# A decoder layer on eight cores: constants written by GpSimd, tokens in a transfer per batch, the rope table issued behind the first copy, the first scores inside a projection

## The chip, the cores and the metric

The program runs on the 8 cores of one Trainium2 chip, which share no data. 16 batches of 128 tokens are divided among them, two per core. Each core has TensorE (matrix products, PE in the profile), VectorE (DVE), ScalarE (ACT), GpSimd (POOL) and SyncE (SP), which here only issues transfers. The time is device microseconds of the slowest core, median of several runs.

## The reference

One decoder layer in float32, width 256, three blocks with a layer norm ahead of each and a residual behind it: self-attention with 32 query heads, 8 key heads of 64, rotary embedding, a mask and a sink per head; a cross-attention on latents of width 64 in 16 heads; a mixture of 8 experts with the best 2. What the change touches is the first block:

```
x = x + attn(layernorm(x))
q, k, v = split(layernorm(x) @ W_qkv)                  # 2048, 512, 512 columns
q, k = rope(q, cos, sin), rope(k, cos, sin)
s = q @ k.T / sqrt(64)
mask = (q_pos >= k_pos) & (q_pos < k_pos + 64)
s = where(mask, -inf, s)
w = softmax(concat([s, sink]))[..., :-1]
x = x + (w @ v) @ W_out
```

In the expert block the triangle `tri` breaks ties between two equal router values.

## The kernel before

The order of work is written out by hand, engine by engine, and semaphores tie the engines together. The unit of the self-attention is one of SU = 4 groups of 8 heads per batch (`scores`, `peaks`, `exponentials`, `normalise`, `turn_weights`, `weigh_values`, `project_out`, each with the number of the unit n).

**Start.** SyncE (from line 366) issues x for both batches in one transfer of 256 KB, the first 512 KB chunk of W_qkv in two halves, chunk 1, the mask (64 KB), the sinks (16 KB), chunks 2 to 5, and then the weights of the cross-attention's folding (`wqr_sb`, `wkcq_sb`), of the output and the small tables, with the triangle `tri_sb` last among these. ScalarE issues the identity (64 KB, line 1358) and the rope table (32 KB, line 1359) on its own queue before its first instruction. GpSimd fills `no_mask` with zero (line 1546), then waits for mask and sinks, places the sinks (line 1520), and casts chunks 4 and 5 (`high_half`, line 1516).

**Norm.** VectorE (`first_norms`) takes the statistics of both batches (line 843), aggregates (864), subtracts the mean (850), and then works out the inverse root by steps. TensorE transposes the centred tokens (`turn_norm`, line 409, through the identity) and ScalarE copies them (`take_tokens`, line 1234) into `xn_whole`.

**Projections.** Batch 0 has six (k, q0 to q3, v), one chunk of W_qkv each (`project`, line 454), into two PSUM banks in turn. Each is two products over the halves c = 0 and 1 of the width. Behind each, ScalarE copies the unrotated half of every head (`take_plain`, line 1255), VectorE multiplies the rest by the rope table (`rotate`, line 937) and adds (`add_rotated`, line 948), TensorE transposes (`turn_qk`, line 409), and ScalarE copies into `q_t` or `k_t` (`take_qk`, lines 1261 and 1266). Between these, ScalarE and VectorE split each chunk into a high and a low half for batch 1 (`split`, lines 1229 and 914). `scores` (489) reads `q_t`; `peaks` (968) reads the scores, mask and sinks; the next scores wait for the peaks before them. `fold_queries` (562) multiplies cross-attention weights with each other and needs `wqr_sb` and `wkcq_sb`.

**Banks.** Transpositions share two PSUM banks in the order of the list TURNS; each waits until the result two places before it has been read.

The order on TensorE around the change is

```
turn_norm(0); project k; project q0; turn_qk k; project q1; turn_qk q0
scores(0); turn_qk q1; project q2; project q3; scores(1)
turn_qk q2; turn_norm(1); project v; fold_queries(0); scores(2)
```

Of the kernel before, what the change touches and what calls it, by code (L numbers as in the profile page):

```python
# [24 lines left out]
ALU = mybir.AluOpType  # L25
# [5 lines left out]
NB = BATCHES // NCORES  # L31
P = 128
# [33 lines left out]
TURNS = [("ln", 0), ("k", 0), ("q0", 0), ("q1", 0), ("q2", 0), ("ln", 1), ("q3", 0), ("p0", 0), ("p1", 0),  # L66
# [12 lines left out]
def decoder_layer(nc, x, ctx, wqkv, wout, sink, wqr_t, wkr_t, wkcq_t, wq, wkckv, wo_t, router, norm_w,  # L79
                  experts, ident, mask, rope, rope_c, tri, out):  # L80
    with ExitStack() as stack:
# [104 lines left out]
        ld_x, ld_const, ld_ident, ld_ctx = sem("ld_x"), sem("ld_const"), sem("ld_ident"), sem("ld_ctx")  # L186
# [166 lines left out]
        def _(sp):  # L353
# [12 lines left out]
            sp.dma_start(X[:], x.rearrange("b s d -> s b d")).then_inc(ld_x, 16)  # L366
# [4 lines left out]
            sp.dma_start(mask_sb[:], mask).then_inc(ld_const, 16)  # L371
            sp.dma_start(sink_sb[:], sink.partition_broadcast(P)).then_inc(ld_const, 16)
            load_chunk(2, wqkv[:, 2])
            for k in range(3, NPROJ):
                load_chunk(k, wqkv[:, k])
# [7 lines left out]
            for dst, src in ((router_sb, router), (norm_sb, norm_w), (tri_sb, tri)):  # L383
                sp.dma_start(dst[:], src).then_inc(ld_ffn, 16)
# [22 lines left out]
        def _(pe):  # L407
# [32 lines left out]
            def project(b, what):  # L440
                seq = PROJ.index(what)
                wait_proj_bank(pe, "proj", b, seq)
                if b == 0:
# [7 lines left out]
                    for c in range(DC):  # L451
                        if seq == 0 and c == 1:
                            pe.wait_ge(*loaded)
                        last = nc.tensor.matmul(proj_bank("proj", b, seq)[:], xn_whole[:, c, :], chunk[:, c, :],  # L454
# [246 lines left out]
            pe.wait_ge(ld_ident, 16)  # L701
# [7 lines left out]
            scores(0)  # L709
            turn_qk(0, "q1")  # L710
            project(0, "q2")
            project(0, "q3")
            scores(1)
            turn_qk(0, "q2")
            turn_norm(1)
# [100 lines left out]
        def _(dve):  # L816
# [41 lines left out]
            def first_norms():  # L858

                for b in range(NB):  # L860
                    statistics(b, b)
                dve.wait_ge(stats, NB)
                for b in range(NB):
                    last = nc.vector.bn_aggr(ln_mv[:, b, :], ln_st[:, b, :])
                yield from then(last)
                for b in range(NB):
                    center_tokens(b, b)
# [160 lines left out]
            def router_weights():  # L1028

                dve.wait_ge(ld_ffn, 16 * 3)  # L1030
# [84 lines left out]
            dve.wait_ge(ld_x, 16)  # L1115
            weave(first_norms())
            dve.wait_ge(ld_rope, 16)
            split(0)
# [6 lines left out]
            add_rotated(0, "q1")  # L1125
            split(2)
            dve.wait_ge(ld_const, 16 * 2)
            peaks(0)
# [515 lines left out]
```

## Time and profile before

| | us |
|---|---|
| median of 3 runs | 144.24 |
| lowest and highest | 143.12, 146.45 |
| the profiled execution's own time | 143.25 |
| its span on the slowest core (core 0) | 141.4 |
| spans of the other seven cores | 138.6 to 139.6 |

| engine, core 0 | busy us | share |
|---|---|---|
| TensorE | 128.6 | 91% |
| TensorE weight loads | 95.4 | 67% |
| VectorE | 98.3 | 70% |
| ScalarE | 96.1 | 68% |
| GpSimd | 64.7 | 46% |

A span runs from the first to the last instruction of a core. An instruction row gives its start, its length, the engine, the line of the kernel, what it writes and reads, and in brackets how long the engine stood idle before it and what ended that. Several instructions of a kind in a row are one row; its length then reaches from the first start to the last end.

### The profile page before, as it was taken

Reading aid. Unit: us, or ns where it says so; the run is one execution under the profiler, and the core shown is the slowest. Engines: PE = TensorE matmul, PEld = TensorE weight load, DVE = VectorE, ACT = ScalarE, POOL = GpSimd, SP = SyncE. Lnnn points to the kernel's source line nnn. Section 1 sums busy time; section 2 is a strip of 40 time slices with the busy share of each in tenths; the row PEclk is TensorE's granted clock in tenths of the full one; section 3 lists DMA queues with packets and bytes.
Section 4 is the critical chain, followed back from the end, with each engine's and each line's share of the span. In section 5 each row is a group of like instructions: output and inputs, shape, how many; then the busy total and the mean of one; then the engine's idle time right before and its main releaser. Section 6 shows DMA issues by size and latency. Waiting matters only on the chain.

```text
span 141.4 us, 2991 instructions; the slowest of 8 cores (138.6 to 141.4 us)
## 1 busy us (share of the span) xinstructions
PE 128.6 (91%) x942; PEld 95.4 (67%) x942; DVE 98.3 (70%) x428; ACT 96.1 (68%) x302; POOL 64.7 (46%) x87
## 2 busy tenths in 40 slices
PE   0179869999999999999999999999999999989992
PEld 0024354698769687786969696775979767778892
DVE  0727799998596965647699260884885969489771
ACT  4124647999969688879959799689475494634430
POOL 1002220424999774995959699913205040330000
DMA  5799999993089997999100000000000000000011
GB/s 118 143 276 314 289 234 249 216 359 137 0 264 223 292 374 251 265 290 367 63 5 0 0 5 0 0 2 0 5 2 0 0 0 0 5 2 0 0 39 39
DMA packets 5696, 17.07 MB, mean 121 GB/s; under 512 B 1488, under 2 KB 2384, under 8 KB 5200
## 3 DMA queue, kind: packets, MB, share of 16 engines
q1 hardware_dynamic: 5392, 16.77, 40.9%
q8 instruction: 8, 0.13, 0.4%
q10 hardware_dynamic: 288, 0.10, 0.3%
q14 instruction: 8, 0.07, 0.2%
HBM read 16.61 MB, written 0.26 MB: 119 GB/s over the span
## 4 chain that ended last, share of the span: by engine, by line
PE 79%; DVE 9%; DMA 5%; ACT 3%; issue 2%; SPq 0%; DVEq 0%; ACTq 0%
PE turn_ps L409 13%; PE score_ps L489 9%; PE proj_ps L454 8%; PE pv_ps L527 8%; PE y_ps L416 5%; PE y_ps L426 5%; PE y_ps L418 5%; DMA stage<-in_wqkv 5%; PE proj_ps L622 4%; PE proj_ps L416 3%; PE proj_ps L607 3%; PE proj_ps L562 3%; PE proj_ps L426 3%; PE proj_ps L585 2%; PE proj_ps L422 2%
## 5 line engine op out<-in xcount | busy, mean ns | idle before, releaser
L1289 ACT ACTIVATE probs<-probs,neg_peak 128x129 f32<-128x129 f32 (+1 forms) x96 | 37.3, 394 | 1.5 <-DVE neg_peak L968 1.4
L1488 POOL TENSOR_TENSOR probs<-probs,inv_sum 128x1024 f32<-128x1024 f32 (+2 forms) x16 | 23.0, 1446 | 25.3 <-DVE inv_sum L984 25.2
L1289 ACT ACTIVATION_READ_ACCUMULATOR probs<-probs,neg_peak 128x1 f32 x96 | 18.4, 192 | 0.0
L968 DVE CUSTOM_DVE_ANT_0 probs<-score_ps,mask_sb,probs 128x128 f32<-128x128 f32 x64 | 18.2, 346 | 0.0
L1509 POOL TENSOR_TENSOR big_w_lo<-stage,big_w_hi 128x256 fp32r<-128x256 f32 x24 | 16.8, 736 | 2.9 <-ACT big_w_hi L1229 2.9
L409 PE MATMUL turn_ps<-ident_sb,probs 128*128 128x128 f32 x112 | 16.2, 277 | 0.3 <-POOL probs L1528 0.2
L409 PEld LDWEIGHTS turn_ps<-ident_sb,probs 128*128 128x128 f32 x112 | 12.6, 141 | 5.1 <-issue 2.4
L454 PE MATMUL proj_ps<-stage,xn_whole 128*128 128x512 f32 x24 | 14.1, 736 | 1.5 <-DMA stage<-in_wqkv 1.5
L489 PE MATMUL score_ps<-k_t,q_t 64*128 64x128 f32 x192 | 13.9, 285 | 0.7 <-ACT q_t L1266 0.7
L489 PEld LDWEIGHTS score_ps<-k_t,q_t 64*128 64x128 f32 x192 | 11.6, 187 | 3.7 <-issue 2.0
L914 DVE TENSOR_TENSOR head_out_lo<-pv_ps,head_out_hi 128x512 fp32r<-128x512 f32 x12 | 8.2, 687 | 7.4 <-ACT head_out_hi L1309 7.4
L1229 ACT ACTIVATE big_w_hi<-stage 128x1024 fp32r<-128x1024 f32 x10 | 10.3, 1052 | 2.9 <-DMA stage<-in_wqkv 2.9
L1509 POOL TENSOR_TENSOR wout_lo<-stage,wout_hi 128x256 fp32r<-128x256 f32 x16 | 11.2, 732 | 2.0 <-ACT wout_hi L1229 2.0
L1309 ACT ACTIVATE head_out_hi<-pv_ps 128x512 fp32r<-128x512 f32 x12 | 7.1, 594 | 6.6 <-PE pv_ps L527 6.6
L454 PEld LDWEIGHTS proj_ps<-stage,xn_whole 128*128 128x128 f32 x24 | 5.1, 233 | 7.7 <-issue 6.4
L914 DVE TENSOR_TENSOR big_w_lo<-stage,big_w_hi 128x1024 fp32r<-128x1024 f32 x6 | 8.1, 1366 | 2.8 <-ACT big_w_hi L1229 2.8
L937 DVE SCALAR_TENSOR_TENSOR rot<-proj_ps,ln_also,rope_sb 128x256 f32<-128x256 f32 x16 | 7.0, 476 | 4.3 <-ACT roped L1255 4.3
L1498 POOL TENSOR_TENSOR roped<-rot 128x128 f32<-128x128 f32 x12 | 6.2, 541 | 7.1 <-DVE rot L937 7.1
L1303 ACT ACTIVATE probs_t<-turn_ps 128x512 f32<-128x512 f32 x11 | 6.6, 596 | 3.7 <-PE turn_ps L409 3.7
L416 PE MATMUL y_ps<-wout_hi,head_out_hi 128*128 128x256 f32 x32 | 8.6, 302 | 0.0
L527 PE MATMUL pv_ps<-probs_t,v_n 128*64 128x512 f32 x32 | 8.6, 614 | 0.0
L418 PE MATMUL y_ps<-wout_lo,head_out_hi 128*128 128x256 f32 x32 | 7.9, 279 | 0.0
(159 smaller groups left out, 298.1 us busy)
## 6 DMA issues: line engine op xcount, KB each, us to landing
stage<-in_experts SPq DMA_DIRECT2D x6, 512.0 KB, 12.8
stage<-in_wqkv SPq DMA_DIRECT2D x5, 512.0 KB, 9.4
stage<-in_wout SPq DMA_DIRECT2D x4, 512.0 KB, 11.1
wq_sb<-in_wq SPq DMA_DIRECT2D x2, 1024.0 KB, 6.8
wo_sb<-in_wo_t SPq DMA_DIRECT2D x1, 2048.0 KB, 15.4
wkcq_sb<-in_wkcq_t SPq DMA_DIRECT2D x2, 768.0 KB, 18.3
wqr_sb<-in_wqr_t SPq DMA_DIRECT2D x1, 768.0 KB, 14.3
stage<-in_wqkv SPq DMA_DIRECT2D x2, 256.0 KB, 7.1
```

The costliest lines, as they stand in the source:

```text
L409: return nc.tensor.transpose(dst, src, ident_sb[:])
L416: nc.tensor.matmul(ps, left[0], right[0], start=start and i == 0, stop=False)
L418: nc.tensor.matmul(ps, left[0], right[1], start=False, stop=False)
L426: last = nc.tensor.matmul(ps, left[1], right[0], start=False, stop=stop and i == len(pairs) - 1)
L454: last = nc.tensor.matmul(proj_bank("proj", b, seq)[:], xn_whole[:, c, :], chunk[:, c, :], start=c == 0, stop=c == DC - 1)
L489: last = nc.tensor.matmul(score_ps[j][:, m * P:(m + 1) * P], queries_of(n)[rows_j, m, :], k_t[b][rows_j, u, :], start=True, stop=True)
L527: last = nc.tensor.matmul(pv_ps[j * HD:(j + 1) * HD, :], values, probs_t[j][:], start=True, stop=True)
L914: return nc.vector.tensor_tensor(dst, whole, hi.bitcast(F32), ALU.subtract)
L968: last = nc.vector.tensor_tensor_reduce(out=rows[buf][:, h, 1:P + 1], in0=score_ps[half][:, i * P:(i + 1) * P], in1=(mask_sb if masked els ...
L1289: last = nc.scalar.activation(rows[buf][:, h, 0:count], rows[buf][:, h, 1:1 + count], ACT.Exp, bias=neg_peak[:, buf, h:h + 1], scale=-1.0, ...
L1488: last = nc.gpsimd.tensor_tensor(probs[n % 4][:, part, :], probs[n % 4][:, part, :], inv_sum[:, n % 4, part][:, :, None].to_broadcast([P, ...
L1509: last = nc.gpsimd.tensor_tensor(lo[:, cols], landing(k)[0][:, cols], hi[:, cols].bitcast(F32), ALU.subtract)
```

## The change

- GpSimd writes the identity, the mask and the triangle with selects on `no_mask`; their three transfers go.
- x comes in one transfer per batch: batch 0 on SyncE's queue, batch 1 on ScalarE's, each with its own semaphore. VectorE takes statistics, aggregate and centring of batch 0 before those of batch 1.
- The rope table's transfer is issued by ScalarE behind the first copy of turned tokens. VectorE waits for it behind the low half of chunk 0.
- The sinks are issued behind chunk 2.
- On TensorE the q2 projection starts before the first scores, which run between its two halves. The transposition of batch 1's tokens goes ahead of that of q2.
- On VectorE the first peaks go ahead of the low half of chunk 2.

```diff
-TURNS = [("ln", 0), ("k", 0), ("q0", 0), ("q1", 0), ("q2", 0), ("ln", 1), ("q3", 0), ("p0", 0), ("p1", 0),
+TURNS = [("ln", 0), ("k", 0), ("q0", 0), ("q1", 0), ("ln", 1), ("q2", 0), ("q3", 0), ("p0", 0), ("p1", 0),
...
-            sp.dma_start(X[:], x.rearrange("b s d -> s b d")).then_inc(ld_x, 16)
+            sp.dma_start(X[:, 0, :], x[0]).then_inc(ld_x[0], 16)
...
             load_chunk(1, wqkv[:, 1])
-            sp.dma_start(mask_sb[:], mask).then_inc(ld_const, 16)
-            sp.dma_start(sink_sb[:], sink.partition_broadcast(P)).then_inc(ld_const, 16)
             load_chunk(2, wqkv[:, 2])
+            sp.dma_start(sink_sb[:], sink.partition_broadcast(P)).then_inc(ld_sink, 16)
...
-            for dst, src in ((router_sb, router), (norm_sb, norm_w), (tri_sb, tri)):
+            for dst, src in ((router_sb, router), (norm_sb, norm_w)):
...
+                        if c == 1:
+                            between()
                         last = nc.tensor.matmul(proj_bank("proj", b, seq)[:], xn_whole[:, c, :], chunk[:, c, :],
...
-            pe.wait_ge(ld_ident, 16)
+            pe.wait_ge(ident_made, 1)
...
             turn_qk(0, "q0")
-            scores(0)
+            project(0, "q2", lambda: scores(0))
             turn_qk(0, "q1")
-            project(0, "q2")
             project(0, "q3")
             scores(1)
+            turn_norm(1)
             turn_qk(0, "q2")
-            turn_norm(1)
             project(0, "v")
...
                 for b in range(NB):
+                    dve.wait_ge(ld_x[b], 16)
                     statistics(b, b)
-                dve.wait_ge(stats, NB)
-                for b in range(NB):
-                    last = nc.vector.bn_aggr(ln_mv[:, b, :], ln_st[:, b, :])
-                yield from then(last)
-                for b in range(NB):
+                    dve.wait_ge(stats, b + 1)
+                    yield from then(nc.vector.bn_aggr(ln_mv[:, b, :], ln_st[:, b, :]))
                     center_tokens(b, b)
...
             weave(first_norms())
+            split(0)
             dve.wait_ge(ld_rope, 16)
-            split(0)
             rotate(0, "k")
...
             add_rotated(0, "q1")
+            dve.wait_ge(mask_made, 2)
+            dve.wait_ge(tri_made, 1)
+            peaks(0)
             split(2)
-            dve.wait_ge(ld_const, 16 * 2)
-            peaks(0)
...
-            nc.scalar.dma_start(ident_sb[:], ident).then_inc(ld_ident, 16)
-            nc.scalar.dma_start(rope_sb[:], rope).then_inc(ld_rope, 16)
+            nc.scalar.dma_start(X[:, 1, :], x[1]).then_inc(ld_x[1], 16)
             act.wait_ge(zeroed, 1)
             nc.scalar.activation(table_keeper[:], no_mask[:, 0:1], ACT.Exp)
             take_tokens(0)
+            nc.scalar.dma_start(rope_sb[:], rope).then_inc(ld_rope, 16)
             split(0)
...
+            take_tokens(1)
             take_qk(0, "q2")
-            take_tokens(1)
...
+            def constants():
+
+                nc.gpsimd.affine_select(out=mask_sb[:], in_=no_mask[:], pattern=[[1, P]], compare_op=ALU.is_gt,
+                                        fill=MASKED, base=0, channel_multiplier=-1).then_inc(mask_made, 1)
+                pool.wait_ge(mask_made, 1)
+                nc.gpsimd.affine_select(out=mask_sb[:], in_=mask_sb[:], pattern=[[1, P]], compare_op=ALU.is_gt,
+                                        fill=0.0, base=64, channel_multiplier=-1).then_inc(mask_made, 1)
+                nc.gpsimd.affine_select(out=tri_sb[:], in_=no_mask[:, 0:64].rearrange("p (i j) -> p i j", i=8),
+                                        pattern=[[-1, 8], [1, 8]], compare_op=ALU.is_ge, fill=1.0, base=0,
+                                        channel_multiplier=0).then_inc(tri_made, 1)
+
             nc.gpsimd.memset(no_mask[:], 0.0).then_inc(zeroed, 1)
-            pool.wait_ge(ld_const, 16 * 2)
+            pool.wait_ge(zeroed, 1)
+            nc.gpsimd.affine_select(out=ident_sb[:], in_=no_mask[:], pattern=[[1, P]], compare_op=ALU.not_equal,
+                                    fill=1.0, base=0, channel_multiplier=-1).then_inc(ident_made, 1)
+            constants()
+            pool.wait_ge(ld_sink, 16)
             for u in range(SU):
                 place_sinks(u)
```

## Rows read from the trace of the kernel before

**Rows 1.** Each core's span and mean granted TensorE clock

```profile
core 0: 141.4 us, clock 1.000
...
core 3: 138.6 us, clock 1.000
...
core 5: 139.6 us, clock 1.000
```

**Rows 2.** The chain of work that ended last, core 0, by engine

```profile
PE 79%; DVE 9%; DMA 5%; ACT 3%; issue 2%; SPq 0%; DVEq 0%; ACTq 0%
```

**Rows 3.** TensorE in order of time, core 0 (start, length, instruction, idle before)

```profile
7.79 6.78 PE L454 MATMUL proj_ps<-stage,xn_whole 128*128 128x512 f32 x8 [1.50 <-DMA stage<-in_wqkv]
14.41 0.60 PE L409 MATMUL turn_ps<-ident_sb,roped 128*128 128x128 f32 x4
...
17.39 0.66 PE L409 MATMUL turn_ps<-ident_sb,roped 128*128 128x128 f32 x4 [0.66 <-DVE roped L948]
18.73 1.16 PE L489 MATMUL score_ps<-k_t,q_t 64*128 64x128 f32 x16 [0.69 <-ACT q_t L1266]
20.44 0.66 PE L409 MATMUL turn_ps<-ident_sb,roped 128*128 128x128 f32 x4 [0.54 <-DVE roped L948]
...
24.46 1.16 PE L489 MATMUL score_ps<-k_t,q_t 64*128 64x128 f32 x16
25.55 0.66 PE L409 MATMUL turn_ps<-ident_sb,roped 128*128 128x128 f32 x4
...
28.07 1.97 PE L562 MATMUL proj_ps<-wkcq_sb,wqr_sb 96*64 96x128 f32 x32
```

**Rows 4.** The same view of the folding on core 3, then core 5

```profile
25.26 1.97 PE L562 MATMUL proj_ps<-wkcq_sb,wqr_sb 96*64 96x128 f32 x32
...
26.15 1.97 PE L562 MATMUL proj_ps<-wkcq_sb,wqr_sb 96*64 96x128 f32 x32 [0.33 <-DMA wkcq_sb<-in_wkcq_t]
```

**Rows 5.** TensorE's weight loads in order of time, core 0

```profile
9.62 0.50 PEld L454 LDWEIGHTS proj_ps<-stage,xn_whole 128*128 128x128 f32 x2 [1.35 <-DMA stage<-in_wqkv]
```

**Rows 6.** Instructions on the chunks, core 0, to 22 us: count, ns min/median/max

```profile
L454 PE MATMUL proj_ps<-stage,xn_whole x15: 592/595/1207, 7.8 to 21.8; 128*128 128x512 f32 x15
```

**Rows 7.** Stretches, core 0: busy PE, PEld, DVE, ACT, POOL, PEclk, DMA share, GB/s

```profile
4.00:5.00 1.00, 0.00 (x0) 0.00 (x0) 0.90 (x4) 0.00 (x0) 0.00 (x0) 1.00 0.53 77
...
6.00:7.00 1.00, 0.30 (x2) 0.00 (x0) 0.89 (x7) 0.38 (x1) 0.00 (x0) 1.00 0.98 228
```

**Rows 8.** Transfers issued in 0 to 20 us, core 0: size, us to landing

```profile
wqr_sb<-in_wqr_t SPq DMA_DIRECT2D x1, 768.0 KB, 14.3
...
ident_sb<-in_ident ACTq DMA_DIRECT2D x1, 64.0 KB, 3.1
...
rope_sb<-in_rope ACTq DMA_DIRECT2D x1, 32.0 KB, 6.7
```

**Rows 9.** VectorE in order of time, core 0

```profile
4.07 0.75 DVE L843 BATCH_NORM_STATS2 ln_st<-X 128x6 f32<-128x256 f32 x2 [4.07 <-DMA X<-in_x]
...
12.24 0.88 DVE L937 SCALAR_TENSOR_TENSOR rot<-proj_ps,ln_rs,rope_sb 128x256 f32<-128x256 f32 x2 [0.19 <-ACT roped L1255]
...
16.03 1.31 DVE L948 TENSOR_TENSOR roped<-rot 128x128 f32<-128x128 f32 x2
...
20.31 1.21 DVE L914 TENSOR_TENSOR big_w_lo<-stage,big_w_hi 128x1024 fp32r<-128x1024 f32 x1
...
23.92 0.88 DVE L937 SCALAR_TENSOR_TENSOR rot<-proj_ps,ln_also,rope_sb 128x256 f32<-128x256 f32 x2 [0.22 <-ACT roped L1255]
24.83 0.49 DVE L948 TENSOR_TENSOR roped<-rot 128x128 f32<-128x128 f32 x2
```

**Rows 10.** GpSimd in order of time, core 0

```profile
0.72 0.20 POOL L1546 MEMSET no_mask<- 128x128 f32 x1 [0.29 <-POOLq L1629]
...
15.95 1.04 POOL L1516 CAST big_w_hi<-stage 128x1024 fp32r<-128x1024 f32 x1 [3.21 <-DMA stage<-in_wqkv]
```

**Rows 11.** The rope table's transfer on core 1

```profile
rope_sb<-in_rope ACTq DMA_DIRECT2D x1, 32.0 KB, 4.1
```

More of the change, by code:

```diff
@@ L183, in decoder_layer @@
         y_ps = bank("y_ps")
-        ld_x, ld_const, ld_ident, ld_ctx = sem("ld_x"), sem("ld_const"), sem("ld_ident"), sem("ld_ctx")
+        ld_x = [sem(f"ld_x{b}") for b in range(NB)]
+        ld_sink, ld_ctx = sem("ld_sink"), sem("ld_ctx")
+        ident_made, mask_made, tri_made = sem("ident_made"), sem("mask_made"), sem("tri_made")
         ld_rope = sem("ld_rope")
@@ L438, in turn_norm, with project @@
                 last.then_inc(ln_turned, 1)
-            def project(b, what):
+            def project(b, what, between=nothing):
                 seq = PROJ.index(what)
@@ L1028, in router_weights @@
             def router_weights():
-                dve.wait_ge(ld_ffn, 16 * 3)
+                dve.wait_ge(ld_ffn, 16 * 2)
                 for c in range(DC):
@@ L1114, in _ @@
             dve.wait_ge(zeroed, 1)
-            dve.wait_ge(ld_x, 16)
             weave(first_norms())
+            split(0)
             dve.wait_ge(ld_rope, 16)
-            split(0)
             rotate(0, "k")
```

## The prediction

> **What bounds the kernel now.** I began with the span of each core [rows 1]: the slowest, core 0, takes 141.4 us, the others 138.6 to 139.6. The chain that ended last [rows 2] is TensorE for 79%. So I asked where TensorE is not yet saturated, and read its instructions in order of time on core 0 [rows 3]. Up to 28.07 us there are gaps: 1.50 us for the first weights, 0.66 and 0.54 us for rotated heads, and 0.69 us for the copy that the first scores read. Behind the folding of the cross-attention queries (line 562) TensorE runs almost without a pause. Cores 3 and 5 [rows 4] start that folding at 25.26 and 26.15 us. Taken from their spans this leaves 113.34 and 113.45 us; core 0 leaves 141.4 - 28.07 = 113.33. So what follows that point is the same length on a fast core and on the slowest, and a gain ahead of it reaches the end one for one. The metric is the slowest core; the whole question is when core 0 reaches this folding.
>
> **Core 0 before that point.** Its first half chunk of weights lets the k projection start at 7.79 us [rows 3]; the second half is loaded into the array only at 9.62, after 1.35 us of waiting for its transfer [rows 5]. A projection's matmul takes 1,207 ns at most and 595 ns in the median [rows 6]: the early ones run at about half speed, the 1.2 GHz level against 2.4, although the windows print a clock of 1.00 throughout [rows 7]. Then VectorE is the slower partner: from the q0 addition at 16.03 to the first peaks it pauses for nothing [rows 9], and TensorE waits for its q0 and q1 additions at 17.39 and 20.44.
>
> **The change, part by part.**
>
> *Bytes ahead of the weights.* The identity (64 KB, 3.1 us to landing) leaves and the rope table (32 KB, 6.7 us) goes behind the first token copy [rows 8]; both shared the DMA engines with x and the first weights. x stays 256 KB. So 96 KB less stand before the second weight half. In 6 to 7 us core 0 moved 228 GB/s, in 4 to 5 us 77 [rows 7]: 96 KB are 0.43 us at the first rate, 1.28 us at the second. I take 0.43, as the end of the wait lies on the side of the higher rate. The lower bound is 0: the trough at 4 to 5 us may be set by something other than the bytes. The second half's wait also hides whatever happens to the first half.
>
> *Tokens per batch.* Batch 0's statistics begin with its own 128 KB. In front of the transposition one of two statistics goes (0.75 us for two, so 0.38) [rows 9]; the transposition could begin at some 5.2 us instead of 5.64. Batch 1 rides on ScalarE's queue at the same time, so the first 128 KB need not land sooner. This lies wholly beside the weights: on core 0 TensorE waits for them at 7.79 anyway. Cost and gain: 0; where the weights are earlier than the tokens the gain is up to 0.4 on the first half only. VectorE's own chain to the scales grows by one aggregate wait, about 0.2 us around 8 us, and nothing reads it before the k projection ends after 11 us.
> The Trainium skill, "DMA: Bandwidth & Descriptors", Issuing engines are not separate DMA queues, says that transfers started by different engines run on the same 16 DMA engines and interleave, so a second issuer saves only issue time; by it the split of x brings nothing but the earlier statistics, which is the 0 taken here.
>
> *Constants on GpSimd.* Three selects of 128x128 and one of 128x64. The trace has no select. Below, the fill of 128x128 takes 0.20 us; above, the cast of 128x1024 takes 1.04 [rows 10]. After the fill ends at 0.92 the identity is there between 1.1 and 2.0, the rest by 1.7 to 5.1. TensorE reads the identity at 5.2 or later; mask and triangle are read after 18 us. I take 0.5 each, all done by 3, before VectorE begins; at 1.04 the last would lie beside the centring, still inside the wait for weights. Cost 0. If the cover went, the whole of the excess would go onto the first transposition.
> A GpSimd instruction can hold VectorE up: the q0 addition at 16.03 took 1.31 us beside the cast at 15.95 [rows 9, 10]. The Trainium skill, "SBUF — State Buffer", Who interferes with whom, has the rule behind it: a VectorE operation with two SBUF inputs and a GpSimd operation that reads SBUF exclude each other for a whole instruction. By it the selects would delay VectorE only if they reached its additions, so the sum stays as it is.
>
> *Mask, triangle and sinks.* The mask's 64 KB leave SyncE's queue ahead of chunk 2, the sinks move one 512 KB chunk back. Each later chunk comes (96 + 64 - 32) KB = 128 KB sooner, since the rope table now lies ahead of them: 0.57 us at 228 GB/s. The sinks were placed while GpSimd had nothing else; a chunk of 512 KB later (2.2 us) they are still placed before its cast at 15.95 and the first peaks at 21.5. Cost 0. The triangle was the last small transfer of its batch in the queue; nothing waits for what stands behind it: 0.
>
> *Rope behind the first copy.* TensorE's transposition ended 1.50 us before 7.79, at 6.29 [rows 3]; now 5.85, and with a copy of some 0.4 us ScalarE issues the table at 6.3. Its next work waits for weights, so the issue is free. To landing it took 6.7 us on core 0 and 4.1 on core 1 [rows 8, 11]: 10.4 to 13.0 us. Its reader, the k rotation, started at 12.24 [rows 9] and would now want it at 11.8. I take landing in time (the identity and x that it shared with are gone), with 1.2 us late at the upper end. Behind it are all of VectorE's rotations, and TensorE's k transposition.
>
> *First scores inside the q2 projection, first peaks before chunk 2's low half.* Two projections and the q1 transposition lie between 20.44 and 24.46 [rows 3]: less 0.5 for the transposition, 1.76 each, 0.88 a half. On the old times: q0's transposition ends at 18.05; the q2 half to 18.9 fills the 0.69 us gap; scores (1.1) to 20.0; other half to 20.9, which covers the 0.54 gap; q1's transposition to 21.4, q3 to 23.1, second scores to 24.2, then the norm transposition (0.22). VectorE: its q1 addition ends at 20.4, peaks take from 21.5 to 23.7, so 2.2 us [rows 9], and end at 22.6, in time for the second scores; low half to 23.8, q2 rotation and addition (0.88 and 0.49) to 25.2. So the q2 transposition goes at 25.25 instead of 25.55, with the norm one already done, 0.2 us. TensorE could have been a full 1.2 us ahead, but VectorE's unchanged total gives back 0.7. Gain 0.3 + 0.2 = 0.5. The bank order that moves with it makes the q3 transposition wait for VectorE's low half of batch 1's tokens, made after q3's rotation and the second peaks: 25.2 + 0.9 + 2.2 + 0.5 = 28.8. TensorE has v (1.76), the folding (1.97) and the third scores (1.1) ahead of it: 25.75 + 4.8 = 30.6. The margin is 1.8 us, cost 0.
>
> *Sum for core 0.* 0.43 + 0.5 = 0.93, rounded to 0.95 as a peaks start that no longer waits adds a little. Folding at 27.1, span 140.45. The profiled execution took 143.25 for a span of 141.4, so 1.85 lie around it: 142.3. The median shown is 144.24, 1.0 above that execution, so I forecast 144.24 - 0.95 = 143.3. On the fast cores the fold's own weights bind soon: core 5 already waited 0.33 us for them [rows 4], and those come only 0.57 sooner; they are not the slowest and don't set the time.
>
> **The rivals.**
> - *The bytes don't move the weights* (0.15). For it: the trough of 77 GB/s with a DMA share of only 0.53 [rows 7], so the engines weren't full. Against: the share is 0.98 from 6 us on. Only 0.5 is gained: 143.7.
> - *Core 0 stops being a straggler* (0.16). Its folding is 1.92 us behind core 5's, half of it the half-speed matmuls and half late weights. If both go, core 5 is the slowest: 26.15 - 0.5 + 113.45 + 1.85 = 140.95, 2.3 less than 143.25, so 141.9; with the collision of 16.03 gone too, 141.3. For it: core 0 started least favourably. Against: with core 5 as the slowest the time before would be 139.6 + 1.85 = 141.45, and all three timed runs (143.12 to 146.45) lie above that, so some core is late each time.
> - *The rope table is late a little* (0.10): landing at 13.0, 1.2 late. The k addition was done at 13.64 and its transposition came at 14.41 behind TensorE's q0 [rows 3, 9], which absorbs 0.7 to 0.8: 0.4 lost, 143.7.
> - *The rope table queues behind the weights* (0.04), the other side. A transfer issued at 7.6 on SyncE's queue took 14.3 us [rows 8]; at that price the table lands at 20.6, 8.8 late. Less 0.75 of slack and 0.95 gained it is 7.1 us slower: 151.3. It cancels the gain from a landing at 13.5 on and decides for slower by 2% from 16.4 on. For it: the DMA engines are full then. Against: it has a queue of its own, and on that queue 6.7 us was the worst on this core beside 768 KB of x and weights.
> The Trainium skill, "DMA: Bandwidth & Descriptors", Queues, rings and completion order, has each DMA engine take turns between its queues packet by packet, which would let the table pass the backlog; no row of the trace has a small transfer on this queue beside a backlog of the other alone.
> - *The sum as worked out* (0.55): 143.3.
>
> **Numbers.** Likeliest 143.3. The range goes down to a straggler cured in part (141.6) and up to a rope table 1 us late with a median at the upper end (144.8). 2% are 2.9 us, about what a measurement can tell from no change here; only a cured straggler with its collision gone reaches it below (0.08), only the queued table above (0.04); within 2% 0.88.
>
> **What would show it.** Right: on the slowest core the second load of the k projection near 9.2; no gap before the first scores; the k rotation released by ScalarE; q2's transposition released by VectorE's addition; span less the start of the folding still 113.4. Wrong: a VectorE wait for the rope table ahead of the k rotation, an identity made after 5 us, or a second load still at 9.6. What would make the forecast wrong most easily is which core straggles, and by how much.

## The result and the profile after

The changed kernel takes 147.21 us (median of 4 runs, 146.62 to 147.45), the kernel before, timed beside it, 143.84. The ratio is 1.0245, 95% interval 1.0181 to 1.0309: slower by 1.8 to 3.1%, where 143.3 us was forecast, with a chance of 0.88 for a change within 2%. A program on all eight cores is in a slower state in some executions; every ratio compares executions outside that state, while a time in us is the median of all, so the times need not divide to the ratios.

The spans of the cores come first, as in [rows 1]:

```profile
core: us from the first to the last instruction, mean granted TensorE clock
core 0: 140.5 us, clock 1.000
core 1: 143.9 us, clock 0.988
core 2: 141.1 us, clock 0.998
core 3: 143.2 us, clock 0.988
core 4: 144.4 us, clock 0.986
core 5: 143.4 us, clock 0.987
core 6: 144.0 us, clock 0.988
core 7: 145.5 us, clock 0.977
```

Core 0, the slowest before, is now the fastest and even 0.9 us better than it was. Six others take 143 to 146, and just those show a granted clock below 0.99. The two cores above 0.99 are the two fastest.

The page of core 7 shows the loss in two places: the clock in 40 slices of 3.6 us, and the chain that ended last, by engine and by line.

```profile
PEclk9999758999999999999999999999999999999999
...
PE 74%; DVE 11%; DMA 8%; ACT 2%; issue 2%; DVEq 0%; ACTq 0%
PE turn_ps L410 13%; PE score_ps L492 8%; PE pv_ps L530 8%; DMA rope_sb<-in_rope 6%; PE y_ps L417 5%; PE y_ps L427 5%; PE y_ps L419 5%; PE proj_ps L457 4%; PE proj_ps L625 4%; PE proj_ps L417 3%; PE proj_ps L610 3%; PE proj_ps L565 3%; PE proj_ps L427 3%; DMA X<-in_x 2%; PE proj_ps L588 2%; PE proj_ps L423 2%
```

TensorE falls from 79% of the chain [rows 2] to 74%, and the rope table's transfer alone has 6% of the span, some 8.7 us. The clock dips in the fifth to seventh slice, between 14.5 and 25.5 us. So next comes that stretch, in order of time: first VectorE on core 7.

```profile
10.76 1.23 DVE L914 TENSOR_TENSOR big_w_lo<-stage,big_w_hi 128x1024 fp32r<-128x1024 f32 x1 [2.13 <-ACT big_w_hi L1229]
15.09 0.88 DVE L937 SCALAR_TENSOR_TENSOR rot<-proj_ps,ln_rs,rope_sb 128x256 f32<-128x256 f32 x2 [3.11 <-DMA rope_sb<-in_rope]
16.00 1.33 DVE L948 TENSOR_TENSOR roped<-rot 128x128 f32<-128x128 f32 x2
```

The k rotation, released by ScalarE at 12.24 in [rows 9], now waits 3.11 us for the rope table. On the eight cores it starts between 13.70 and 16.12. On core 7 it comes so late that the k addition meets GpSimd's cast (16.09) and takes 1.33 us instead of 0.49: the collision that [rows 9, 10] showed for q0 is now on k's path. TensorE on core 7, from the projections to the folding:

```profile
9.62 4.41 PE L457 MATMUL proj_ps<-stage,xn_whole 128*128 128x512 f32 x6 [0.88 <-DMA stage<-in_wqkv]
17.39 1.12 PE L410 MATMUL turn_ps<-ident_sb,roped 128*128 128x128 f32 x4 [3.36 <-DVE roped L948]
18.30 3.62 PE L457 MATMUL proj_ps<-stage,xn_whole 128*128 128x512 f32 x4
...
32.21 1.97 PE L565 MATMUL proj_ps<-wkcq_sb,wqr_sb 96*64 96x128 f32 x32
```

And the same on core 0:

```profile
8.87 3.55 PE L457 MATMUL proj_ps<-stage,xn_whole 128*128 128x512 f32 x6 [0.22 <-DMA stage<-in_wqkv]
15.16 0.66 PE L410 MATMUL turn_ps<-ident_sb,roped 128*128 128x128 f32 x4 [2.74 <-DVE roped L948]
15.65 1.88 PE L457 MATMUL proj_ps<-stage,xn_whole 128*128 128x512 f32 x4
...
18.76 1.16 PE L492 MATMUL score_ps<-k_t,q_t 64*128 64x128 f32 x16
...
24.91 0.66 PE L410 MATMUL turn_ps<-ident_sb,roped 128*128 128x128 f32 x4 [0.31 <-DVE roped L948]
...
27.22 1.97 PE L565 MATMUL proj_ps<-wkcq_sb,wqr_sb 96*64 96x128 f32 x32
```

Two things are to be seen. TensorE stands still ahead of the k transposition for 3.36 and 2.74 us (1.06 to 5.12 over the cores), since it has nothing to do between the q0 projection and the rotated k. And the q1 projection behind it takes 3.62 us on core 7 and 1.88 on core 0. The windows of core 7 name the reason (the clock stands behind POOL):

```profile
14.00:16.00 2.00, 0.03 (x1) 0.00 (x0) 0.88 (x2) 0.47 (x1) 0.19 (x1) 1.00 1.14 355
16.00:18.00 2.00, 0.61 (x3) 0.61 (x4) 2.00 (x4) 0.00 (x0) 1.10 (x1) 0.56 0.98 225
18.00:20.00 2.00, 2.00 (x5) 0.97 (x4) 1.97 (x4) 1.46 (x2) 1.07 (x1) 0.50 1.00 205
```

TensorE was busy for 0.03 us of the window from 14 to 16, and the granted clock goes to 0.56 and 0.50 of full speed, the 1.2 GHz level, and is still at 0.50 in the window from 20 to 22 us. On core 0 it is 1.00 in each of these windows. So a late table can cost twice: the wait, and a slower restart (on six of the eight cores, as the distances in the last experiment show). Both end ahead of the folding, and what follows that is unchanged: 145.5 - 32.21 = 113.3 us on core 7, 140.5 - 27.22 = 113.3 on core 0, as before.

The landing itself, in the table of transfers (issue to landing): core 0, and core 4, the worst.

```profile
rope_sb<-in_rope ACTq DMA_DIRECT2D x1, 32.0 KB, 8.2
```

```profile
rope_sb<-in_rope ACTq DMA_DIRECT2D x1, 32.0 KB, 10.9
```

The eight cores have 8.2 to 10.9 us; before, issued at the start, 4.1 to 7.0 ([rows 8, 11] are two of them).

### The profile page after: what moved, and what is told of

The parts are those of the page before. It is cut to its first block, busy times and chain, and to the rows that moved or that the text cites. A ratio compares the mean times of both kernels' runs of the same rounds, so it can differ in the third digit from the quotient of the medians.

```text
span 145.5 us, 2998 instructions; the slowest of 8 cores (140.5 to 145.5 us)
## 1 busy us (share of the span) xinstructions
PE 131.2 (90%) x942; PEld 96.6 (66%) x942; DVE 98.6 (68%) x428; ACT 96.1 (66%) x302; POOL 65.7 (45%) x91
## 4 chain that ended last, share of the span: by engine, by line
PE 74%; DVE 11%; DMA 8%; ACT 2%; issue 2%; DVEq 0%; ACTq 0%
PE turn_ps L410 13%; PE score_ps L492 8%; PE pv_ps L530 8%; DMA rope_sb<-in_rope 6%; PE y_ps L417 5%; PE y_ps L427 5%; PE y_ps L419 5%; PE proj_ps L457 4%; PE proj_ps L625 4%; PE proj_ps L417 3%; PE proj_ps L610 3%; PE proj_ps L565 3%; PE proj_ps L427 3%; DMA X<-in_x 2%; PE proj_ps L588 2%; PE proj_ps L423 2%
## 5 line engine op out<-in xcount | busy, mean ns | idle before, releaser
L457 PE MATMUL proj_ps<-stage,xn_whole 128*128 128x512 f32 x24 | 16.3, 806 | 1.4 <-DMA stage<-in_wqkv 0.9
L492 PEld LDWEIGHTS score_ps<-k_t,q_t 64*128 64x128 f32 x192 | 11.6, 187 | 3.7 <-issue 2.0
L1509 POOL TENSOR_TENSOR wout_lo<-stage,wout_hi 128x256 fp32r<-128x256 f32 x16 | 12.2, 795 | 1.8 <-ACT wout_hi L1229 1.8
L410 PE MATMUL turn_ps<-ident_sb,roped 128*128 128x128 f32 x40 | 7.3, 311 | 4.0 <-DVE roped L948 3.7
L1498 POOL TENSOR_TENSOR roped<-rot 128x128 f32<-128x128 f32 x12 | 5.3, 459 | 12.0 <-DVE rot L937 12.0
L410 PEld LDWEIGHTS turn_ps<-ident_sb,roped 128*128 128x128 f32 x40 | 5.1, 157 | 8.2 <-DVE roped L948 4.7
L457 PEld LDWEIGHTS proj_ps<-stage,xn_whole 128*128 128x128 f32 x24 | 5.6, 263 | 7.4 <-issue 3.9
L914 DVE TENSOR_TENSOR big_w_lo<-stage,big_w_hi 128x1024 fp32r<-128x1024 f32 x6 | 8.7, 1457 | 2.1 <-ACT big_w_hi L1229 2.1
## 6 DMA issues: line engine op xcount, KB each, us to landing
stage<-in_wqkv SPq DMA_DIRECT2D x5, 512.0 KB, 10.4
```

What stands on the lines that cost most here:

```text
L410: return nc.tensor.transpose(dst, src, ident_sb[:])
L492: last = nc.tensor.matmul(score_ps[j][:, m * P:(m + 1) * P], queries_of(n)[rows_j, m, :], k_t[b][rows_j, u, :], start=True, stop=True)
L914: return nc.vector.tensor_tensor(dst, whole, hi.bitcast(F32), ALU.subtract)
L1509: last = nc.gpsimd.tensor_tensor(lo[:, cols], landing(k)[0][:, cols], hi[:, cols].bitcast(F32), ALU.subtract)
```

## The experiments

Each is timed against the kernel before on the same chip, which took 143.24 us beside the four from "rope table at the start" to "constants and tokens alone", 143.31 beside the three kernels with one run each and the one with the table behind the activation, 142.66 beside "TensorE kept busy" and "half way", and 142.59 beside "first". Where three rounds or more were run, the ratio has a 95% interval. "Folding" is the start of the cross-attention folding (line 565, 562 before), mean over the cores and slowest core, from the profiled execution.

| kernel | us | ratio to before | rope table, issue to landing | folding, mean / slowest |
|---|---|---|---|---|
| before | 143.84 | | 4.1 to 7.0 | 26.2 / 28.1 |
| changed | 147.21 | 1.0245 [1.0181, 1.0309] | 8.2 to 10.9 | 30.0 / 32.2 |
| rope table at the start | 142.99 | 0.998 [0.9938, 1.0022] | 3.5 to 6.2 | 26.7 / 27.9 |
| before, rope table late | 149.03 | 1.0385 [1.0316, 1.0455] | 7.9 to 9.9 | 30.6 / 33.3 |
| before, new order alone | 143.15 | 0.996 [0.9921, 1.0] | 4.1 to 6.8 | 25.9 / 26.6 |
| constants and tokens alone | 143.71 | 0.9982 [0.9933, 1.0031] | 3.7 to 5.8 | 26.3 / 28.0 |
| rope table from GpSimd's queue | 143.93 | one run | 6.7 to 7.8 | 26.8 / 28.9 |
| chunk 2 held back | 144.59 | one run | 3.0 to 4.3 | 28.3 / 29.5 |
| rope table in two halves | 146.22 | one run | 6.8 to 7.5, and 7.5 to 9.0 | 29.8 / 31.2 |
| rope table behind the activation | 142.84 | 1.0016 [0.9963, 1.0068] | 3.5 to 5.7 | 26.0 / 27.7 |
| TensorE kept busy | 144.46 | 1.0116 [1.0049, 1.0184] | 7.9 to 9.3 | 28.0 / 29.6 |
| rope table half way | 142.77 | 1.0018 [0.9976, 1.0059] | 8.0 to 9.8 | 26.2 / 27.4 |
| rope table first | 143.04 | 1.0023 [0.9985, 1.0061] | 2.4 to 3.1 | |

**Undo the one move.** The changed kernel with the table issued at the start, behind batch 1's x:

```diff
             nc.scalar.dma_start(X[:, 1, :], x[1]).then_inc(ld_x[1], 16)
+            nc.scalar.dma_start(rope_sb[:], rope).then_inc(ld_rope, 16)
...
             take_tokens(0)
-            nc.scalar.dma_start(rope_sb[:], rope).then_inc(ld_rope, 16)
             split(0)
```

> The changed kernel with one line moved: the rope table is issued by ScalarE at the start again, right behind batch 1 of x. Theory (the table, issued at 5.5 us, waits behind the weights already queued and holds VectorE's k rotation): no wait for the table any more, time 142.3 to 143.4, about 1 us under the kernel before. Rival A (the new order of scores and peaks costs the time): still 146 or more. Rival B (the selects, or x in two transfers, cost it): still 146 or more.

Measured: 142.99 us, ratio 0.998. The table lands 3.5 to 6.2 us after its issue, and the whole loss is gone. On core 3, its slowest, VectorE's k rotation waits for ScalarE again:

```profile
12.38 0.88 DVE L937 SCALAR_TENSOR_TENSOR rot<-proj_ps,ln_rs,rope_sb 128x256 f32<-128x256 f32 x2 [0.33 <-ACT roped L1255]
```

**Do only that move.** The kernel before, with nothing changed but the place of the table (VectorE's wait for it goes behind its first weight split, as in the changed kernel):

```diff
-            nc.scalar.dma_start(rope_sb[:], rope).then_inc(ld_rope, 16)
...
             take_tokens(0)
+            nc.scalar.dma_start(rope_sb[:], rope).then_inc(ld_rope, 16)
```

> The kernel before with only the rope table moved behind the first copy of turned tokens (and VectorE's wait for it behind chunk 0's low half). Theory: all of the loss and more, since none of the gains is there: 147 to 149, the table 8 to 11 us from issue to landing. Rivals A and B: 143 to 144.5, as before.

Measured: 149.03 us, ratio 1.0385. The move alone makes the kernel slower, and by more than the whole change did. What the other 1.4% are has not been taken apart; the table was issued at 6.2 to 6.8 us here, against 5.2 to 6.2 in the changed kernel. On its slowest core, core 6, are all three signs, the wait, the collision with the cast (1.33 us) and the half-speed projection: first VectorE, then TensorE.

```profile
16.22 0.88 DVE L937 SCALAR_TENSOR_TENSOR rot<-proj_ps,ln_rs,rope_sb 128x256 f32<-128x256 f32 x2 [5.77 <-DMA rope_sb<-in_rope]
17.13 1.33 DVE L948 TENSOR_TENSOR roped<-rot 128x128 f32<-128x128 f32 x2
```

```profile
18.52 1.11 PE L409 MATMUL turn_ps<-ident_sb,roped 128*128 128x128 f32 x4 [5.84 <-DVE roped L948]
19.42 3.62 PE L454 MATMUL proj_ps<-stage,xn_whole 128*128 128x512 f32 x4
```

**The other parts.** First the kernel before with only the new order (scores inside the q2 projection, peaks ahead of chunk 2's low half, and, not printed here, batch 1's tokens turned ahead of q2 with the order of the banks):

```diff
-            scores(0)
+            project(0, "q2", lambda: scores(0))
             turn_qk(0, "q1")
-            project(0, "q2")
...
-            split(2)
             peaks(0)
+            split(2)
```

> The kernel before with only the new order (first scores inside the q2 projection, batch 1's token transposition ahead of q2's, first peaks ahead of chunk 2's low half). Theory: 0.3 to 0.5 us faster than before, the folding 0.3 to 0.5 us sooner. Rival A: 2 to 3.5 us slower.

Measured: 143.15 us, ratio 0.996 with an interval that ends at 1.0. Then the rest alone: the changed kernel with the table at the start and the old order, of which the main lines are

```diff
+            nc.scalar.dma_start(rope_sb[:], rope).then_inc(ld_rope, 16)
...
-            project(0, "q2", lambda: scores(0))
+            scores(0)
             turn_qk(0, "q1")
+            project(0, "q2")
```

> The changed kernel with the rope table issued at the start and the old order of scores and peaks: what is left are the constants on GpSimd, x per batch and the sinks behind chunk 2. Theory: 0.4 to 0.6 us faster than before, the second half of the first chunk some 0.4 us sooner. Rival B: 2 to 3.5 us slower.

Measured: 143.71 us, 0.9982. Neither part is clear of no change. Constants, tokens, bytes and order together, in the four kernels that have them all and an earlier table (0.998, 1.0016, 1.0018, 1.0023), are worth nothing that these runs resolve.

**Why the table lands late.** Three runs change what else the DMA engines hold. First another queue: GpSimd issues the table, at about the same moment.

```diff
-            nc.scalar.dma_start(rope_sb[:], rope).then_inc(ld_rope, 16)
...
+            pool.wait_ge(ln_turned, 1)
+            nc.gpsimd.dma_start(rope_sb[:], rope).then_inc(ld_rope, 16)
```

> The changed kernel with the rope table issued from GpSimd's queue when TensorE has turned the first tokens, at about 5 us, so at the same time and backlog as in the changed kernel. If the DMA engines' backlog holds it, whichever queue it comes by: 8 us or more again, 146 to 148. If ScalarE's and SyncE's queues hold each other up ahead of the engines: under 5 us to landing, 142.5 to 143.5.

Measured, in one execution: 143.93 us; issue to landing 6.7 to 7.8 us. VectorE still waits for the table on every core, up to 4.27 us on core 5:

```profile
13.76 0.88 DVE L937 SCALAR_TENSOR_TENSOR rot<-proj_ps,ln_rs,rope_sb 128x256 f32<-128x256 f32 x2 [4.27 <-DMA rope_sb<-in_rope]
```

So another queue gives back some two microseconds (7.2 us in the mean against 9.3), and not the delay. Both expectations missed: the latency lies between them, and so does the time, nearer to the lower. Next the backlog itself: SyncE issues chunk 2 only when the table has landed.

```diff
             load_chunk(1, wqkv[:, 1])
+            sp.wait_ge(ld_rope, 16)
             load_chunk(2, wqkv[:, 2])
```

> The changed kernel with SyncE waiting for the rope table before it issues chunk 2 and all behind it, so that at the table's issue only chunks 0 and 1 are in the queue. Backlog theory: the table lands in 3 to 5 us instead of 8 to 11 and no longer holds VectorE; later chunks come later, so the time may stay above 144. If the 256-byte rows are slow in themselves: still 8 us or more.

Measured, in one execution: 144.59 us; issue to landing 3.0 to 4.3 us from the same late issue, 5.78 on core 0. VectorE waits for ScalarE again, and the wait has gone to the weights of q1 and q2, as these rows of core 0 say (VectorE, then TensorE):

```profile
10.61 0.87 DVE L938 SCALAR_TENSOR_TENSOR rot<-proj_ps,ln_rs,rope_sb 128x256 f32<-128x256 f32 x2 [0.85 <-ACT roped L1256]
```

```profile
16.90 1.10 PE L458 MATMUL proj_ps<-stage,xn_whole 128*128 128x512 f32 x2 [1.54 <-DMA stage<-in_wqkv]
```

The late issue is harmless by itself; what SyncE has queued beyond chunk 1 makes it late. Then the table in two transfers, of partitions 0 to 63 and 64 to 127, with VectorE waiting for both:

```diff
-            nc.scalar.dma_start(rope_sb[:], rope).then_inc(ld_rope, 16)
+            nc.scalar.dma_start(rope_sb[0:64], rope[0:64]).then_inc(ld_rope, 16)
+            nc.scalar.dma_start(rope_sb[64:128], rope[64:128]).then_inc(ld_rope, 16)
```

> The changed kernel with the late rope table in two transfers of 64 partitions each, one behind the other. If each row of the table takes turns with rows of the weights, the first half lands in about half the time of the whole (4 to 5 us) and the second at 8 to 11. If the table waits as a whole for what was issued before it, both land within about 1 us of each other at 8 to 11. Time as for the changed kernel, 146 to 148.

Measured, in one execution: 146.22 us. On core 4 the halves are issued at 5.43 and 5.99 and take 7.4 and 8.8 us; over the cores the first half takes 6.8 to 7.5 us and the second 7.5 to 9.0. That is neither half the time of the whole nor two landings within 1 us: some 0.6 us between the issues become 1.3 to 2.7 us between the landings. Half the size takes 2.2 us less in the mean than the whole (7.1 against 9.3), and on cores 0 and 2 it lands ahead of chunk 2, so size may have a part in the delay; but the second half, for which VectorE waits, lands at 13.5 to 15.1, about as late as the whole table.

**When the table is issued.** A first attempt at a middle point placed it behind ScalarE's first activation (the one that draws its function table in):

```diff
             nc.scalar.activation(table_keeper[:], no_mask[:, 0:1], ACT.Exp)
+            nc.scalar.dma_start(rope_sb[:], rope).then_inc(ld_rope, 16)
             take_tokens(0)
-            nc.scalar.dma_start(rope_sb[:], rope).then_inc(ld_rope, 16)
```

> The changed kernel with the rope table issued by ScalarE at about 2.7 us, behind its table load and ahead of the first copy. If the table waits for what SyncE's queue holds when it is issued, the latency lies between that at the start (4 to 6 us) and that behind the copy (8 to 11): 6 to 8 us, landing at 9 to 10.5, just ahead of its reader; time 142.5 to 144. If the latency belongs to ScalarE's queue once weights flow, whatever the moment, it lands at 11 to 13: 144.5 to 146.

Measured: 142.84 us, 1.0016. It doesn't answer its question, since the transfer went out at 1.28 us, ahead of the activation that stands before it in the program. ScalarE on core 0 (ACTq is its sequencer, which issues transfers):

```profile
1.22 1.28 ACT L1360 ACT_TABLE_LOAD   x1 [1.22 <-PEq L1644]
1.28 0.39 ACTq L1361 DMA_DIRECT2D rope_sb<-in_rope  x1
2.51 0.20 ACT L1360 ACTIVATE table_keeper<-no_mask 128x1 f32<-128x1 f32 x1
```

The sequencer had no wait to hold it, so it ran ahead of the engine. The second attempt puts a wait there, for batch 0's x:

```diff
             nc.scalar.activation(table_keeper[:], no_mask[:, 0:1], ACT.Exp)
+            act.wait_ge(ld_x[0], 16)
+            nc.scalar.dma_start(rope_sb[:], rope).then_inc(ld_rope, 16)
             take_tokens(0)
-            nc.scalar.dma_start(rope_sb[:], rope).then_inc(ld_rope, 16)
```

> The changed kernel with the rope table issued by ScalarE when batch 0's x has landed (near 3.7 us) instead of behind the first token copy (near 5.7 us). By then SyncE has queued the wide gamma row and about a chunk and a half of weights less than at 5.7. Theory (the landing is set by the weights that SyncE has queued by the moment of the issue): a latency of 5 to 8 us, between the 3.5 to 6 of an issue at the start and the 8 to 11 of the changed kernel; landing at 9 to 11.5, VectorE waits for the table for less than 1 us on most cores, the slowest folding at 27 to 29, time 142.8 to 144.8. Rival (any issue behind the start meets the full backlog): a latency of 8 to 11 us here too, landing at 12 to 14.5, folding at 28 to 31, time 145 to 147.

Measured: 142.77 us, 1.0018, at the lower edge of the theory's range in time, but not by its numbers: latency, landing and wait all missed. The table is issued at 3.50 on core 0 and takes 8.4 us, as long as from 5.52; the landing comes 1.8 us earlier because the issue does. The rival had the latency and missed the time. On core 0:

```profile
3.50 0.36 ACTq L1362 DMA_DIRECT2D rope_sb<-in_rope  x1
```

```profile
11.91 0.88 DVE L937 SCALAR_TENSOR_TENSOR rot<-proj_ps,ln_rs,rope_sb 128x256 f32<-128x256 f32 x2 [1.45 <-DMA rope_sb<-in_rope]
```

VectorE waits here too, but a rotation at 11.91 is no later than the 12.24 of before, and six of eight have theirs by 12.16. A landing near 12 is just in time; the changed kernel's 13.7 to 16.1 isn't.

Last the table as the very first transfer of ScalarE's queue:

```diff
+            nc.scalar.dma_start(rope_sb[:], rope).then_inc(ld_rope, 16)
             nc.scalar.dma_start(X[:, 1, :], x[1]).then_inc(ld_x[1], 16)
```

> The changed kernel with the rope table as the very first transfer of ScalarE's queue, ahead of batch 1's x. Theory (a small transfer lands behind what was queued when it was issued): almost nothing is queued, so the table lands 2 to 4 us after its issue, before 5 us, and VectorE never waits for it. Batch 1's x lands up to 0.2 us later, which nothing reads before the second transposition. The time is that of the kernel with the table behind batch 1's x within 0.5 %: 142.3 to 143.3, ratio to the kernel before 0.993 to 1.003. It could be better than both by the order of the scores (0.5 us) if the slowest core is not late for another reason. Rival (the rest of the change costs something by itself which the early table hid): ratio above 1.005.

Measured: 143.04 us, 1.0023, landing 2.4 to 3.1 us after the issue, and no core waits for it. Its folding is left out of the table, as cores 1 and 5 of the profiled execution waited 3.3 and 2.9 us for the weights of the folding.

**What the table queues behind.** Landing is issue plus latency, so the table can be set beside the weight chunks of the same core. In the changed kernel on core 4 the table was issued at 5.16 and landed at 16.1. Chunk 3, issued at 3.59 as the last one ahead of it, took

```profile
stage<-in_wqkv SPq DMA_DIRECT2D x1, 512.0 KB, 12.2
```

and landed at 15.8. The same sums for six pairs of kernel and core, in us:

| kernel, core | table: issued, landed | last chunk landed before it | next chunk: issued, landed |
|---|---|---|---|
| changed, 0 | 5.52, 13.7 | chunk 2, 12.3 | chunk 3: 3.59, 15.5 |
| changed, 4 | 5.16, 16.1 | chunk 3, 15.8 | chunk 4: 5.21, 18.9 |
| changed, 7 | 6.24, 15.1 | chunk 3, 14.3 | chunk 4: 4.96, 16.0 |
| half way, 0 | 3.50, 11.9 | chunk 2, 11.6 | chunk 3: 3.59, 13.5 |
| half way, 4 | 3.39, 13.2 | chunk 2, 13.1 | chunk 3: 3.69, 15.3 |
| chunk 2 held, 0 | 5.78, 8.8 | chunk 1, 8.6 | held |

In four of these rows the table lands 0.2 to 0.3 us (before rounding) behind the last chunk that was issued ahead of it, and ahead of the next, as if both queues were one served in the order of issue. Over all eight cores that holds only in part:

- Chunk 2 held back: 0.2 us behind chunk 1 on every core.
- Half way: 0.2 to 0.4 us behind chunk 2 on every core, though on four of them chunk 3 too had been issued before it, by 0.05 to 0.33 us.
- Changed kernel: behind chunk 2 on every core, by 1.3 to 4.0 us, but ahead of chunk 3, issued some 2 us before it, on six cores (by 0.05 to 1.8 us), and behind it on cores 4 and 7. On every core but 4 it passes at least one chunk, on core 5 three.

So a queue of its own lets the small transfer pass the last part of the backlog, and not the chunks issued 2.5 us or more before it. This also accounts for the middle point: by 3.5 us SyncE has issued chunks 0 to 2, and that much backlog is there whether the table comes at 3.5 or 5.5. What decides how far it passes isn't settled.

The kernel before had the same sign already. On its core 0 the first half chunk was issued at 1.22, the table at 1.19:

```profile
stage<-in_wqkv SPq DMA_DIRECT2D x1, 256.0 KB, 6.4
```

That lands at 7.7, the table at 7.9, and on all eight cores the table lands 0.2 us behind this half chunk. So its 4.1 to 7.0 us went with the landing of the weights beside it.

**What the clock costs.** The changed kernel, with the table issued where it was, but TensorE working through the wait on constants:

```diff
             project(0, "q0")
+            keep_busy(11)
             turn_qk(0, "k")
```

> The changed kernel with eleven 128x128 matmuls on constants put between the q0 projection and the k transposition, so that TensorE works through its wait for the rope table. The table stays late. They are 11 x about 0.28 us = 3.1 us at full clock. Theory (the late table costs twice: VectorE's wait, and a lower granted clock behind TensorE's idle time): the granted clock stays at its upper level after 16 us on every core, the q1 projection takes 1.9 us on every core (3.6 on core 7 of the changed kernel, 1.9 on core 0), the slowest folding starts about 1.5 to 2 us sooner, at 30.2 to 30.7, and the time is 145.2 to 145.7 against 147.2. Rival A (only VectorE's chain counts, the half-speed projection lies beside it): the q1 projection gets faster and the time stays at 147. Rival B (the clock falls for another reason than the idle time, such as the whole of the chip's load): the q1 projection still takes 3 us or more on some cores.

Measured: 144.46 us, 1.0116. In us this is under the range of the theory, but the kernel before was faster too beside it; 1.0116 of 143.84 is 145.5, inside the range. On core 7 the first row below now fills the wait, and the q1 projection takes 1.88 us, as on all eight cores:

```profile
13.81 2.62 PE L700 MATMUL y_ps<-no_mask 128*128 128x128 f32 x22
16.27 0.60 PE L410 MATMUL turn_ps<-ident_sb,roped 128*128 128x128 f32 x4
16.71 1.88 PE L457 MATMUL proj_ps<-stage,xn_whole 128*128 128x512 f32 x4
```

Its windows stay at 1.00:

```profile
14.00:16.00 2.00, 2.00 (x20) 2.00 (x20) 1.97 (x6) 0.47 (x1) 0.00 (x0) 1.00 1.08 309
16.00:18.00 2.00, 2.00 (x12) 1.28 (x12) 1.97 (x4) 1.09 (x2) 1.10 (x1) 1.00 1.01 225
```

From the start of the k transposition to the folding is the same work on every core, with a single wait of 0.31 us (0.43 on core 1), so this distance shows the clock alone. With TensorE kept busy it is 12.00 to 12.06 us on all eight. In the changed kernel it is 12.06 and 12.05 on cores 0 and 2, 13.65 to 13.86 on five others, and 14.82 on core 7. The fall of the clock costs 1.6 to 1.8 us, on core 7 2.8. In time it is 1.0245 against 1.0116, 1.3% or 1.8 us, with intervals that just touch. Not all of that is the clock: in the profiled execution the table also landed 0.8 us sooner in the mean (13.2 to 14.9), and the mean folding came 1.9 us sooner where the distance shrank by 1.4. The remaining 1.0116 against the 1.0018 of the kernel from half way, 1.0% or 1.4 us, is an estimate of the lateness itself. Matmuls that compute nothing thus buy back about half of the loss; an earlier issue buys back all of it.

No version beats the kernel before beyond doubt. The nearest is that kernel with the new order alone, 0.996 with an interval up to 1.0.

## Why the prediction was wrong, step by step

- *Rope behind the first copy: "I take landing in time (the identity and x that it shared with are gone), with 1.2 us late at the upper end".* This step failed, by the first of the signs that the prediction names for being wrong, a VectorE wait for the rope table. The issue came when it was forecast or up to 1.1 us sooner (6.3; 5.16 to 6.24), and the landing was forecast at 10.4 to 13.0 and came at 13.7 to 16.1. Both bounds were latencies of a transfer issued at the start, 6.7 and 4.1 us, when the weights beside it were one half chunk; they were taken as the table's own, with the identity and x as the load. The nearest row for a transfer behind the backlog was the one in the rival, 14.3 us on SyncE's queue; the measured 8.2 to 10.9 lie between 6.7 and 14.3. The bound from above was left out of the range and put into a rival of 0.04.
- *The rival "the rope table queues behind the weights"* had the mechanism: the table waits for transfers queued ahead of it although it has a queue of its own. Its landing (20.6) was too late and its price too high, as it took the latency of a big transfer, which itself has to pass behind all others. Its 16.4 for slower by 2% was too late as well: landings of 13.7 to 16.1 did it, because the sum had neither the fall of the clock (1.6 to 2.8 us, on six cores) nor the collision of k's addition with GpSimd's cast (0.84 us, on core 7). Both stood at nothing in it without a reason given. That "no row of the trace has a small transfer on this queue beside a backlog of the other alone" was true, but the table's landing behind the half chunk pointed the same way. The Trainium skill, "DMA: Bandwidth & Descriptors", Queues, rings and completion order, has each DMA engine change between its queues packet by packet. The inference that this lets the table pass the backlog doesn't hold here: in the changed kernel it passes one to three chunks on seven cores, none on core 4, and on no core chunk 2.
- *Bytes, -0.43.* Not shown. The second half of chunk 0 is loaded at 8.87 on core 0 (9.62 before) but at 9.62 on core 7; over the cores the mean is 8.88 against 8.99 before, inside a spread of 2 us within one kernel.
- *Tokens per batch, 0.* As forecast: the transposition comes at 4.46 (core 4) to 5.54 (core 7), forecast 5.2. On core 7 the first half of the k projection waits for the turned tokens, but its second half waits for weights behind that.
- *Constants on GpSimd, 0.* Right, with the price too high: each select takes 0.29 us against an estimated 0.5, and all are done at 2.37. The first of four:

```profile
1.23 0.29 POOL L1559 TENSOR_SCALAR_AFFINE_SELECT ident_sb<-no_mask 128x128 f32<-128x128 f32 x1 [0.24 <-POOL no_mask L1557]
```

- *Mask and sinks, 0.* Right: on core 7 the sinks are placed at 13.36, before the cast at 16.09.
- *Order, -0.5.* Its marks are there on core 0: the first scores at 18.76 follow the projection without a gap, and the q2 transposition at 24.91 is released by VectorE's addition, 0.31 us of waiting. Alone it is worth 0.4%, some 0.6 us, with an interval from 0 to 0.8%: of the forecast size, and just not clear of nothing.
- *"What follows that point is the same length".* Right: 113.3 or 113.4 us on the slowest core in all profiled executions but two, and it is what makes a loss before the folding reach the end one for one. With the new order alone it is 114.3, on core 4, whose clock stood at 0.81 from 18 to 33 us. With the table first, core 1 waited 3.27 us for the weights of the folding, its clock stood at 0.50 from 29.5 to 36.3 us, and 116.5 us followed the start of the folding.
- *Core 0 as the core to watch.* It failed as a premise. The slowest core differs from kernel to kernel: 0 before, 7 changed, 3, 6 and 4 in the next three of the table. The loss comes from a delay that all eight cores share. The slowest, core 7, doesn't have the latest table (that is core 4, 16.1) but the collision and the longest fall of the clock. For core 0 the forecast numbers came out all but exactly, folding at 27.22 and span 140.5 against 27.1 and 140.45. That is luck: the table landed at 13.7, TensorE waited 2.74 us for it, and the clock happened not to fall.

## What to carry to other kernels

A small transfer that is issued beside a backlog lands among the big transfers queued at that moment, a queue of its own notwithstanding. Here it came behind every chunk issued 2.5 us or more ahead of it, and within 1.8 us of the landing of the one issued some 2 us ahead. Price it by those landings, and look in the trace whether a short latency of it was itself the landing of something beside it. If a reader early in the critical chain needs it, issue it before the weights, which cost nothing that these runs resolve.

Price a new wait of TensorE with the restart behind it: the matmuls after pauses of 2.0 to 5.1 us ran at half speed on six of eight cores here, which cost about as much as the lateness itself. A move whose gain can't be larger than 0.4 us should not put a table that all later work needs at risk.

## What the runs showed of the hardware that wasn't expected

- 32 KB on ScalarE's queue took 2.4 to 3.1 us as the very first transfer, 3.5 to 7.0 when issued at 1.2 to 1.3 us beside the first half chunk, 3.0 to 4.3 with chunks 0 and 1 queued on SyncE's queue, and 7.9 to 10.9 with chunk 2 or more queued. From GpSimd's queue, with the same backlog, it was 6.7 to 7.8.
- Two 16 KB halves, issued 0.6 us apart behind that backlog, landed 1.3 to 2.7 us apart.
- A transfer in ScalarE's program behind an activation, with no wait between them, was issued 1.2 us ahead of that activation.
- A TensorE pause of 2.7 us (core 0) left the granted clock at 1.00; one of 3.36 us (core 7) was followed by 0.56 and then 0.50 in the windows from 16 to 22 us. The length alone doesn't order them: core 1, with 2.73 us, had a q1 projection of 3.17 us, and core 0, with 2.74, of 1.88; core 5, with 2.03, of 3.45; and core 5 of the kernel before with the table late, with 3.44, of 1.88.
